# A fused cross-attention and expert layer: weight loads on another queue, warm-up products in two waits, one maximum and the last gating reordered

### What does this kernel compute?

```python
x = x + jnp.tanh(g_xattn[0]) * xattn(layernorm(x), ctx_1024, Wq, bq, Wk, bk, Wv, bv, Wo, bo)
x = x + jnp.tanh(g_ffn[0]) * ffn(layernorm(x), Wg, bg, W1, W2)

def xattn(x, ctx, ...):
    queries, keys, values = x @ Wq.T + bq, ctx @ Wk.T + bk, ctx @ Wv.T + bv
    attn = softmax(queries @ keys.T / sqrt(256))
    return (x + attn @ values) @ Wo.T + bo

def ffn(x, Wg, bg, W1, W2):
    gates, idx = top_k(x @ Wg.T + bg, 2)
    h = gelu(einsum('nd,erd->enr', x, W1))
    eout = 2.0 * einsum('enr,edr->ned', h, W2)
    return sum over the two experts of softmax(gates) * eout
```

### What does the change do?

Wq and Wk move from ScalarE's DMA queue to SP's, in this order, behind the first four context tiles, and get a semaphore each. One more warm-up product stands behind each of the first two groups of transposes. In the third pair of tiles (g = 2) the transposes of the second pair's maximum go behind score piece 2 instead of piece 1, and the spread of that maximum and the transposes of the fourth pair's queries go behind the first weighted sum and piece 3; ScalarE's order follows. For the last tile, routing and gating go ahead of the work on the hidden tile before it, and the down product of the tile before the last is no longer split.

```diff
@@ sync
             sp.dma_start(ctx_nat[:, 2:third, :], full[:, 2:third, :]).then_inc(ld["ctx0b"], 16)
+            sp.dma_start(wq[:], Wq.rearrange("(a p) d -> p a d", p=P)).then_inc(ld["wq"], 16)
+            sp.dma_start(wk, Wk.rearrange("(a p) d -> p a d", p=P)).then_inc(ld["wk"], 16)
             sp.dma_start(ctx_nat[:, third:2 * third, :], full[:, third:2 * third, :]).then_inc(ld["ctx1"], 16)
@@ tensor
+            keep_busy(WARM_UP)
             pe.wait_ge(s_ident, 1)
             transpose_ctx(0)
+            keep_busy(1)
             transpose_ctx(1)
-
-            pe.wait_ge(ld["wkq"], 32)
+            keep_busy(1)
+
+            pe.wait_ge(ld["wk"], 16)
             pe.wait_ge(s_wq_c, DC)
...
                 scores(g, 1)
+                scores(g, 2)
                 if g == 2:
                     transpose_max(1)
-                scores(g, 2)
-                if g == 2:
-                    spread_max(1)
-                    transpose_xn(3)
                 for i in range(3, NP):
                     weigh(g - 2, i - 3)
                     scores(g, i)
+                    if g == 2 and i == 3:
+                        spread_max(1)
+                        transpose_xn(3)
...
             down(last - 2)
-            down(last - 1, range(2))
 
             pe.wait_ge(s_gated, TILES)
...
-            down(last - 1, range(2, ET))
+            down(last - 1)
             pe.wait_ge(s_final, last - 1)
             for h in range(2):
-                pair = range(2 * h, 2 * h + 2)
                 pe.wait_ge(s_hT_hi, TILES + h)
-                for et in pair:
+                for et in range(2 * h, 2 * h + 2):
                     pe.matmul(down_bank(last), hT_hi[:, 1, et, :], w2T_hi[:, et, :], start=(et == 0), stop=False)
                     pe.matmul(down_bank(last), hT_hi[:, 1, et, :], w2T_lo[:, et, :], start=False, stop=False)
+            for h in range(2):
                 pe.wait_ge(s_hT_lo, TILES + h)
@@ scalar
-            act.dma_start(wk, Wk.rearrange("(a p) d -> p a d", p=P)).then_inc(ld["wkq"], 16)
-            act.dma_start(wq[:], Wq.rearrange("(a p) d -> p a d", p=P)).then_inc(ld["wkq"], 16)
...
                 keep_scores(g, 1)
-                exponentials(g - 1, 0)
+                if g > 2:
+                    exponentials(g - 1, 0)
                 keep_scores(g, 2)
-                exponentials(g - 1, 1)
+                if g > 2:
+                    exponentials(g - 1, 1)
                 for i in range(3, NP):
                     keep_scores(g, i)
+                    if i == 3 and g == 2:
+                        xnT_high(g + 1)
+                        exponentials(g - 1, 0)
+                        exponentials(g - 1, 1)
...
-            hT_high(TILES - 2)
             gelu(TILES - 1)
             gate_of_two(TILES - 1)
+            hT_high(TILES - 2)
@@ vector
-            dve.wait_ge(ld["wkq"], 32)
+            dve.wait_ge(ld["wq"], 16)
...
             hT_low(last - 2)
+            route(last)
             finish(last - 3)
-            route(last)
-            hT_low(last - 1)
             spread_gates(last)
             gate_half(last)
+            hT_low(last - 1)
             finish(last - 2)
-            finish(last - 1)
             for h in range(2):
                 dve.wait_ge(s_hT_hi, TILES + h)
...
+            finish(last - 1)
             finish(last)
```

More of the change, by code:

```diff
@@ L174, in flamingo_layer @@
         B = bank("B")
-        ld = {n: sem("ld_" + n) for n in ("wkq", "bq", "bk", "ctx0", "ctx0b", "ctx1", "ctx2", "wo", "wv", "bvo", "gates",
+        ld = {n: sem("ld_" + n) for n in ("wq", "wk", "bq", "bk", "ctx0", "ctx0b", "ctx1", "ctx2", "wo", "wv", "bvo", "gates",
                                           "x0", "x1", "w1", "w2", "wg")}
@@ L487, in _, with keep_busy @@
             pe.wait_ge(s_warm, 1)
-            for _ in range(WARM_UP):
-                pe.matmul(A[0][:, 0:P], warm[:], warm[:], start=True, stop=True)
+            def keep_busy(n):
+                for _ in range(n):
+                    pe.matmul(A[0][:, 0:P], warm[:], warm[:], start=True, stop=True)
+            keep_busy(WARM_UP)
             pe.wait_ge(s_ident, 1)
             transpose_ctx(0)
+            keep_busy(1)
             transpose_ctx(1)
-            pe.wait_ge(ld["wkq"], 32)
+            keep_busy(1)
+            pe.wait_ge(ld["wk"], 16)
             pe.wait_ge(s_wq_c, DC)
@@ L744, in transpose_hidden, with down @@
                 mm.then_inc(s_hT, 1)
-            def down(t, pairs=range(ET)):
+            def down(t):
                 par = t % 2
@@ L758, in down @@
                     pe.wait_ge(s_final, t)
-                for et in pairs:
+                for et in range(ET):
                     mm = three(down_bank(t), hT_hi[:, par, et, :], hT_lo[:, par, et, :],
                                w2T_hi[:, et, :], w2T_lo[:, et, :], et == 0, et == ET - 1)
-                if et == ET - 1:
-                    mm.then_inc(s_down, 1)
+                mm.then_inc(s_down, 1)
             for i in range(NP):
@@ L877, in _ @@
                 act.dma_start(wq_c[:, :, D - 1], column(bq)).then_inc(ld["bq"], 16)
-            act.dma_start(wk, Wk.rearrange("(a p) d -> p a d", p=P)).then_inc(ld["wkq"], 16)
-            act.dma_start(wq[:], Wq.rearrange("(a p) d -> p a d", p=P)).then_inc(ld["wkq"], 16)
-            with nc.allow_non_contiguous_dma(reason="short vectors"):
                 act.dma_start(bk_col[:], column(bk)).then_inc(ld["bk"], 16)
@@ L1020, in _ @@
                 keep_scores(g, 1)
-                exponentials(g - 1, 0)
+                if g > 2:
+                    exponentials(g - 1, 0)
                 keep_scores(g, 2)
-                exponentials(g - 1, 1)
+                if g > 2:
+                    exponentials(g - 1, 1)
                 for i in range(3, NP):
                     keep_scores(g, i)
+                    if i == 3 and g == 2:
+                        xnT_high(g + 1)
+                        exponentials(g - 1, 0)
+                        exponentials(g - 1, 1)
                     pT_high(g - 1, i - 3)
                     exponentials(g - 1, i - 1)
-                    if i == 3 and g + 1 < GROUPS:
+                    if i == 3 and 2 < g < GROUPS - 1:
                         xnT_high(g + 1)
```

### What did one profiled run look like?

The page is one execution under the profiler, slowest core; times in us unless marked ns, Lnnn a source line. Parts: engine busy times, 40 slices in busy tenths (PEclk is TensorE's granted clock), DMA queues, the critical chain, the costliest instruction groups (busy, mean ns, idle before and its releaser), DMA issues.

```text
span 270.1 us, 5651 instructions
## 1 busy us (share of the span) xinstructions
PE 258.6 (96%) x2088; PEld 253.9 (94%) x2088; DVE 194.5 (72%) x472; ACT 152.2 (56%) x330; POOL 101.9 (38%) x138
## 2 busy tenths in 40 slices
PE   7499999998999999999999999999999999999994
PEld 6389999998999999999999999999999999999993
DVE  0368489789978688688797686677584497777873
ACT  3147454698665666556656564565495374555630
POOL 1002220076166157156247235237678152333310
PEclk9689999999999999999999999999999999999999
DMA  6770330010000000000000000000000001011112
GB/s 197 222 311 2 101 57 1 2 32 0 12 1 2 10 2 0 4 9 0 4 10 2 0 12 0 2 10 1 2 10 4 0 10 47 27 38 41 40 41 79
DMA packets 8131, 9.11 MB, mean 34 GB/s; under 512 B 3797, under 2 KB 6440, under 8 KB 7848
## 3 DMA queue, kind: packets, MB, share of 16 engines
q1 hardware_dynamic: 7016, 8.22, 9.1%
q10 hardware_dynamic: 1088, 0.53, 0.7%
HBM read 5.98 MB, written 2.10 MB: 30 GB/s over the span
## 4 chain that ended last, share of the span: by engine, by line
PE 81%; DVE 7%; ACT 4%; DMA 3%; POOL 2%; issue 2%; ACTq 0%; POOLq 0%; DVEq 0%
PE S L468 12%; PE S L470 12%; PE S L469 12%; PE A L468 10%; PE A L470 10%; PE A L469 10%; DVE max_parts L1209 3%; DMA wq<-in_L_xattn_Wq 3%; PE B L743 1%; PE T L712 1%; PE A L743 1%; PE T L470 1%; PE T L468 1%; PE T L469 1%; PE T L564 1%
## 5 line engine op out<-in xcount | busy, mean ns | idle before, releaser
L468 PE MATMUL S<-xnT_hi,KQ_hi 128*128 128x256 f32 (+1 forms) x208 | 59.0, 284 | 0.0
L470 PE MATMUL S<-xnT_hi,KQ_lo 128*128 128x256 f32 (+1 forms) x208 | 58.3, 280 | 0.0
L469 PE MATMUL S<-xnT_lo,KQ_hi 128*128 128x256 f32 (+1 forms) x208 | 58.2, 280 | 0.0
L468 PE MATMUL A<-VO_hi,pT_hi 128*128 128x258 f32 x192 | 55.3, 288 | 0.0
L470 PE MATMUL A<-VO_hi,pT_lo 128*128 128x258 f32 x192 | 54.5, 284 | 0.0
L469 PE MATMUL A<-VO_lo,pT_hi 128*128 128x258 f32 x192 | 54.3, 283 | 0.0
L414 POOL TENSOR_TENSOR pT_lo<-ctx_nat,pT_hi 128x512 fp32r<-128x512 f32 (+1 forms) x28 | 33.8, 1213 | 48.2 <-ACT pT_hi L954 48.1
L414 POOL TENSOR_TENSOR pT_lo<-sT_odd,pT_hi 128x512 fp32r<-128x512 f32 (+1 forms) x28 | 34.0, 1216 | 38.0 <-ACT pT_hi L954 38.0
L468 PEld LDWEIGHTS S<-xnT_hi,KQ_hi 128*128 128x128 f32 (+1 forms) x208 | 38.3, 184 | 0.5 <-issue 0.5
L469 PEld LDWEIGHTS S<-xnT_lo,KQ_hi 128*128 128x128 f32 (+1 forms) x208 | 38.3, 184 | 0.0
L470 PEld LDWEIGHTS S<-xnT_hi,KQ_lo 128*128 128x128 f32 (+1 forms) x208 | 38.2, 184 | 0.0
(11 more groups left out here) (198 smaller groups left out, 648.4 us busy)
## 6 DMA issues: line engine op xcount, KB each, us to landing
X<-in_x SPq DMA_DIRECT2D x2, 1024.0 KB, 11.8
out<-X SPq DMA_DIRECT2D x7, 256.0 KB, 2.0
ctx_nat<-in_ctx SPq DMA_DIRECT2D x2, 512.0 KB, 5.9
ctx_nat<-in_ctx SPq DMA_DIRECT2D x2, 256.0 KB, 4.2
w_kv<-in_L_ffn_W SPq DMA_DIRECT2D x1, 512.0 KB, 4.0
w_out<-in_L_ffn_W SPq DMA_DIRECT2D x2, 256.0 KB, 5.0
pT_lo<-pT_hi SPq DMA_DIRECT2D x8, 63.0 KB
w_kv<-in_L_xattn_Wk ACTq DMA_DIRECT2D x1, 256.0 KB, 5.0
```

Of the source, the lines that this page charges most:

```text
L468: pe.matmul(dst, lhs_hi, rhs_hi, start=first, stop=False)
L469: pe.matmul(dst, lhs_hi, rhs_lo, start=False, stop=False)
L470: return pe.matmul(dst, lhs_lo, rhs_hi, start=False, stop=last)
```

### What were the times without the change?

| | before |
|---|---|
| time, median of 3 runs | 271.94 us |
| profiled execution, its own time | 271.97 us |
| its span | 270.1 us |
| TensorE matmuls busy | 258.6 us (96%) |
| TensorE weight loads busy | 253.9 us (94%) |
| VectorE busy | 194.5 us (72%) |
| ScalarE busy | 152.2 us (56%) |
| GpSimd busy | 101.9 us (38%) |
| share of TensorE in the chain that ended last | 81% |
| share of VectorE, ScalarE, DMA, GpSimd in that chain | 7%, 4%, 3%, 2% |

### What was predicted before the run?

The prediction took TensorE, busy for 96% of the span, as the bound, so only its waits could be won: 4.8 + 0.7 + 0.7 = 6.2 us, giving 265.7 us, with 264.2 to 267.6 us as the range.

### What happened to the run time?

New time over old: 0.9727, so faster.

The kernel after takes 264.54 us, the median of four runs (264.53 to 264.77), beside 271.97 us for the kernel before (271.89 to 272.3): a ratio of 0.9727, with a 95% interval of 0.9710 to 0.9744, or 7.4 us less.

The account below looks back on a forecast made before the run.

Parts of the forecast that it names:

- the start: TensorE's 4.2 us wait for Wq and Wk: landing them behind only four context tiles was to gain 4.8 us.
- the limit on the start: First pair's statistics: X's first half, expected at about 18.3 us, lets them move by 3.8 us at most.
- The slack of 1.2 us: Between GpSimd's moments (24.99 us) and ScalarE's normalization (26.23 us): lets the rest move by up to 5.0 us.
- The second maximum: TensorE's 0.8 us wait for the second pair's maximum: one more score piece in front hides it, gaining 0.7 us.
- The last tile: TensorE's 0.7 us wait for the last tile's gating: earlier routing brings GpSimd's half forward, gaining 0.7 us at the end.

### Why the prediction came out as it did

The prediction was 265.7 us with 264.2 to 267.6 us as the range; measured were 264.54 us. The direction, the bound and the places were right: TensorE is the bound, and each of the three places gave a gain that reached the end. The three terms were forecast as 4.8, 0.7 and 0.7 us and measured in the traces as 5.84, 0.84 and 0.79 us; the first is the start, up to the first product with the context, which began at 17.99 us before and at 12.15 us after. What limits the start was forecast wrongly, and the sum came near all the same.

**The main cause**, with 5.84 of the 7.4 us, is the order in which the loads land; 2.2 us of it came by way of the clock, as told below. The last load that the start needs lands at 9.94 us in the kernel before and in the kernel after (9.75 to 10.15 us in the traces of five variants), whichever queue carries it. Before, that load was Wq, and 8.05 us of work stood behind it: the key product, the transposes of nine more context tiles and their evictions. After, it is the context's last tiles, with 2.21 us behind them, since the key product is done while they land. Putting the weights behind the whole context, but on the new queue, took the time back to 269.75 us, 5.2 us more than the kernel after (4.4 us in the traces); moving the two loads alone brought the kernel before to 266.36 us, 5.4 us less than the 271.75 us beside it. The Trainium skill says the same of queues, in "DMA: Bandwidth & Descriptors", section "Issuing engines are not separate DMA queues": loads from several queues run on the same 16 DMA engines and interleave, and another queue saves only issue time. The traces agree, with 9.94 us on one queue and on two.

**The step that failed** was the limit on the start. The prediction took X's landing, not the weights', as what stops the gain: X's first half was to land at about 18.3 us, 0.5 us later than before, which left room for 3.8 to 5.0 us, and 4.8 us was taken. X landed at 16.35 us, 8.9 us after its issue where it had been 10.7 us. Tile X in the kernel after (issue of its first half in us, and issue to landing; the least is the first half's):

```profile
L345 SPq DMA_DIRECT2D X<-in_x x1: 432/432/432, 7.4 to 7.4; - x1
...
DMA to landing us min/median/max: 8.9/10.6/12.4
```

The timeline of the first pair's statistics and normalization in the kernel after:

```profile
14.97 1.36 DVE L1199 SCALAR_TENSOR_TENSOR KQ_lo<-S,small,KQ_hi 128x402 fp32r<-128x402 f32 x2
...
16.37 0.75 DVE L1184 BATCH_NORM_STATS2 x_bn<-X 128x6 f32<-128x256 f32 x2
...
19.08 0.20 POOL L411 TENSOR_TENSOR x_shift<-x_negm,x_rstd 128x2 f32<-128x2 f32 x1
...
20.39 1.08 ACT L906 ACTIVATE xn<-X,x_shift,x_rstd 128x255 f32<-128x255 f32 x2
```

VectorE came to the statistics at 16.33 us, when its last work before them ended, and X landed at 16.35 us: it was there just in time and held VectorE up by a tenth of a microsecond at most (the statistics began 1.40 us behind the start of the work before them, and 1.29 us in the kernel before). The slack of 1.2 us between GpSimd's moments and ScalarE's normalization, which the prediction meant to use up, is still 1.1 us (19.28 to 20.39 us). X was a real limit close by, though: with the two loads moved alone, VectorE waited 0.2 us for it. That the whole start moved by 5.84 us and no more is set by the context's last tiles, a limit that the prediction did not name: they land at 9.94 us and the 2.21 us of work stand behind them. The weights did land about 3 us sooner, as forecast (Wk at about 6.9 us), but the start is not held to that: the key product was done by 8.9 us, before the last landing. That 4.8 us came as near as it did to 5.84 us is luck, since it was worked out from a landing that was expected 2 us too late and that set nothing.

**The clock** was not in the prediction's sum. Before, TensorE stood idle for 4.2 us, its granted clock fell from the 2.4 to the 1.2 GHz level, and the key product took 3.76 us of the chain. With nothing changed but 16 filler products in that idle time, the key product took 1.96 us and the kernel 2.0 us less (269.75 us beside 271.75 us). From the landing of the weights to the first product with the context it was 5.85 us there, so of the start's 5.84 us the clock, with the loads as before, gave 2.2 us and the order 3.6 us. The extra warm-up products of the change are not what kept it up: the two loads moved without them already show the full clock in every window around the key product.

**The second maximum**, TensorE's wait in the third pair, was forecast at 0.7 us, with VectorE's later spread paid from its idle time. That is what the runs show: undoing this part alone made the kernel 0.89 us slower (265.43 us beside 264.54 us), about the length of the wait, and VectorE's idle time later in that pair is 1.92 us without this part and 0.26 us with it.

**The last tile** was forecast at 0.7 us and is 0.79 us shorter, from the fourteenth hidden tile's transposes to the last result, in the trace of the kernel after and in that of the kernel before with this part alone. The forecast had it from GpSimd's half of the gating, 0.7 us sooner. Counted from the fourteenth hidden tile's transposes, that half begins 0.97 us sooner (9.52 to 8.55 us), but it no longer ends the wait: VectorE's low part does, and the last tile's transposes begin 0.74 us sooner (10.43 to 9.69 us). TensorE's wait there got longer, from 0.7 to 1.0 us, and the end still came sooner: the wait ends earlier, and the work that had filled the time is done behind it.

### What carries over to other kernels?

Where several loads must all be in before a kernel can go on, ask what work stands behind each and let the one with the least land last; here the last landing did not move at all, and the start got 5.84 us shorter. Read the granted clock in the stretch behind a long wait: here TensorE lost the 4.2 us of the wait and then another 1.8 us in the key product behind it, which took 3.76 us at half clock and 1.96 us at full clock. When one wait is taken away, work out the landing of every load that could be the next limit, the rest of the same stream too, and do not trust an issue-to-landing time to the microsecond: X's went from 10.7 to 8.9 us here.

### What was not expected of the hardware?

X's first half landed 8.9 us after its issue in the kernel after and 10.7 us in the kernel before, though the loads ahead of it had as many bytes in all. Ahead of it on SP's queue stand tiny transfers: the two gates of 0.5 KB each took 7.9 and 8.7 us from issue to landing before, and 6.2 and 6.8 us after, and from 12 to 14 us the DMA engines moved 8 GB/s before and 226 GB/s after, with X already issued. With the two loads moved alone X's half took 9.4 us, with the weights last on SP's queue 9.0 us, and with the loads as before 10.5 us (filler products added) and 9.8 us (the last tile changed alone). So in these traces it was slower where the weights were on ScalarE's queue, 9.8 to 10.7 us beside 8.9 to 9.4 us; why was not tried.

The granted clock behind the idle TensorE was not the same in every execution of the kernel before. Of the 23 runs beside the experiments, four had a mean clock of 1.000 and took 271.17, 271.35, 271.38 and 272.73 us; the other nineteen had 0.985 to 0.987 and took 271.38 to 272.66 us. Three of the four took 0.6 to 0.7 us less than the median of the runs beside them, and the fourth 1.0 us more. So a mean clock of 1.000 did not make the kernel before 2.0 us shorter, as the filler products did, while with the weights last on SP's queue the three runs at 0.994 were about 1 us shorter than the three at 0.986 to 0.987. There is no trace of a run of the kernel before at 1.000, and what else differed in it stays open.
